# Attention kernel: PSUM banks shared out as four for maxima and two for scores

## The edit

Four banks for maxima, two for scores.

The maxima go round four banks and wait for the reduction four steps back; the scores go round two banks and wait for the exponential two chunks back. As 40 chunks a batch are even, the bank of a chunk is its number modulo two, without the ring's place. The number and the order of the instructions stay.

```diff
-        score_ps = ctx.enter_context(nc.psum_tensor("score_ps", [128, 3, 512], F32))
+        score_ps = ctx.enter_context(nc.psum_tensor("score_ps", [128, 2, 512], F32))
...
-        max_ps = ctx.enter_context(nc.psum_tensor("max_ps", [128, 3, 512], F32))
+        max_ps = ctx.enter_context(nc.psum_tensor("max_ps", [128, 4, 512], F32))
...
-                    wait(pe, exp_done, b * CHUNKS + (chunk - 2))
+                    wait(pe, exp_done, b * CHUNKS + (chunk - 1))
...
-                    bank = score_ps[:, (ring + chunk) % 3]
+                    bank = score_ps[:, chunk % 2]
...
-                    wait(pe, max_done, b * NSTEP + (k - 2))
+                    wait(pe, max_done, b * NSTEP + (k - 3))
...
-                        s = pe.matmul(max_ps[:, k % 3, n * width:n * width + width], half[:, i:8 * T:NTILE],
+                        s = pe.matmul(max_ps[:, k % 4, n * width:n * width + width], half[:, i:8 * T:NTILE],
...
-                    act.activation(probs[kind][:, 512 * n:512 * n + 512], score_ps[:, (ring + chunk) % 3],
+                    act.activation(probs[kind][:, 512 * n:512 * n + 512], score_ps[:, chunk % 2],
...
-                    src = max_ps[:, k % 3, 0:n * width].rearrange("p (n w) -> p n w", n=n)
+                    src = max_ps[:, k % 4, 0:n * width].rearrange("p (n w) -> p n w", n=n)
```

## The computation

```python
# x: (16, 512, 128), 16 heads of 8; K and V have one head, shared by all 16 query heads
n = layernorm(x)
latent = n @ Wc_down
q = (latent @ Wq_up).reshape(B, T, 16, 8)
kv = latent @ Wkv_up
k, v = kv[..., :8], kv[..., 8:]
att = einsum('bthd,bsd->bhts', q, k) / sqrt(8)
att = softmax(where(causal, att, -inf))
x = x + einsum('bhts,bsd->bthd', att, v).reshape(B, T, C) @ Wc_proj
# quantised feed-forward part on a second layer norm
s = max(act_scale, 1e-5)
x = x + (clip(round(layernorm(x) / s), -127, 127) * s) @ (ternary_weight - 1).T + bias
```

## Where the time went without the edit

| what | before |
|---|---|
| measured time, median of 3 | 698.55 us (697.48 to 699.05) |
| profiled execution, its own time | 699.03 us |
| its span | 697.3 us |
| mean granted clock of TensorE | 0.957 |
| PE busy | 602.0 us, 86% |
| DVE busy | 494.3 us, 71% |
| POOL busy | 468.5 us, 67% |
| ACT busy | 444.7 us, 64% |
| chain that ended last, by engine | PE 41%, POOL 16%, ACT 15%, issue 11%, SPq 9%, DVE 4%, DMA 3% |

### One profiled run, no edit

The page is one execution under the profiler, slowest core; times in us unless marked ns, Lnnn a source line. Parts: engine busy times, 40 slices in busy tenths (PEclk is TensorE's granted clock), DMA queues, the critical chain, the costliest instruction groups (busy, mean ns, idle before and its releaser), DMA issues.

```text
span 697.3 us, 16263 instructions
## 1 busy us (share of the span) xinstructions
PE 602.0 (86%) x4808; PEld 326.0 (47%) x4808; DVE 494.3 (71%) x1245; ACT 444.7 (64%) x894; POOL 468.5 (67%) x657
## 2 busy tenths in 40 slices
PE   1458999898997999998898989899999999998851
PEld 1224455555454555555454545455555555454330
DVE  3157867787786778787687878787979887888122
ACT  2202767776757677776568677777768686767641
POOL 7421766768687576768576776767687876757642
PEclk9995999999999999999999999999999999999985
DMA  7323040404122141404112131404131212200100
GB/s 158 86 60 103 7 124 3 128 18 111 36 67 78 20 115 22 122 20 116 34 50 80 32 114 23 124 17 116 30 101 45 71 55 48 73 17 17 33 16 15
DMA packets 83914, 43.72 MB, mean 63 GB/s; under 512 B 30672, under 2 KB 83728, under 8 KB 83728
## 3 DMA queue, kind: packets, MB, share of 16 engines
q1 hardware_dynamic: 82752, 42.34, 23.3%
q10 hardware_dynamic: 1072, 0.27, 0.2%
HBM read 8.66 MB, written 4.19 MB: 18 GB/s over the span
## 4 chain that ended last, share of the span: by engine, by line
PE 41%; POOL 16%; ACT 15%; issue 11%; SPq 9%; DVE 4%; DMA 3%; ACTq 0%; POOLq 0%; DVEq 0%
PE pv_ps L402 13%; PE max_ps L427 10%; ACT probs L538 9%; POOL probs L815 7%; PE score_ps L380 6%; SPq L290 4%; DMA q_rows<-m_parts 3%; POOL ln L784 2%; ACT z L564 2%; SPq L318 2%; PE score_ps L383 2%; PE aux_ps L473 2%; PE aux_ps L462 2%; PE aux_ps L411 1%; PE score_ps L387 1%
## 5 line engine op out<-in xcount | busy, mean ns | idle before, releaser
L625 DVE TENSOR_REDUCE neg_max<-max_ps 128x1 f32<-128x352 f32 (+15 forms) x768 | 376.2, 525 | 139.8 <-PE max_ps L427 138.5
L538 ACT ACTIVATE probs<-score_ps 128x512 f32<-128x512 f32 x640 | 344.3, 605 | 88.6 <-PE score_ps L380 68.6
L815 POOL TENSOR_SCALAR_AFFINE_SELECT probs<-probs 128x512 f32<-128x512 f32 x256 | 280.1, 1107 | 152.3 <-ACT probs L538 152.0
L427 PE MATMUL max_ps<-k_max,q_rows 104*128 104x32 bf16 (+15 forms) x1024 | 244.9, 306 | 18.6 <-DVE neg_max L625 10.2
L427 PEld LDWEIGHTS max_ps<-k_max,q_rows 104*128 104x128 bf16 x1024 | 122.7, 149 | 139.8 <-DVE neg_max L625 81.8
L402 PE MATMUL pv_ps<-probs,v_ones 128*32 128x512 f32 (+3 forms) x2048 | 182.3, 452 | 6.4 <-POOL probs L815 2.9
L380 PE MATMUL score_ps<-q_rows,k_rows 107*128 107x512 bf16 x256 | 90.5, 396 | 22.3 <-ACT probs L538 17.7
L402 PEld LDWEIGHTS pv_ps<-probs,v_ones 128*32 128x32 f32 x2048 | 47.9, 110 | 73.7 <-issue 57.6
L383 PE MATMUL score_ps<-q_rows,k_rows 107*128 107x384 bf16 x256 | 77.8, 331 | 0.3 <-ACT probs L538 0.3
L564 ACT ACTIVATE z<-x,ln 128x128 f32<-128x128 f32 x64 | 26.4, 483 | 61.4 <-POOL ln L823 61.4
L384 PE MATMUL score_ps<-q_rows,k_rows 107*128 107x128 bf16 x256 | 56.1, 219 | 0.0
(11 more groups left out here) (86 smaller groups left out, 541.3 us busy)
## 6 DMA issues: line engine op xcount, KB each, us to landing
q_rows<-q SPq DMA_DIRECT2D x144, 128.0 KB
xa<-in_L_attn_x_dram SPq DMA_DIRECT2D x16, 256.0 KB, 4.6
xr<-in_L_attn_x_dram SPq DMA_DIRECT2D x64, 64.0 KB, 2.5
out_dram<-o_sb SPq DMA_DIRECT2D x64, 64.0 KB, 2.1
k_max<-kf SPq DMA_DIRECT2D x16, 144.0 KB
k_max<-kf SPq DMA_DIRECT2D x16, 108.0 KB
q_rows<-one_hot SPq DMA_DIRECT2D x3, 512.0 KB, 6.7
q_rows<-m_parts SPq DMA_DIRECT2D x96, 8.0 KB, 2.5
```

Of the source, the lines that this page charges most:

```text
L427: s = pe.matmul(max_ps[:, k % 3, n * width:n * width + width], half[:, i:8 * T:NTILE], k_max[ring][0:K_MAX, n64, PAIR * second:PAIR * seco ...
L538: act.activation(probs[kind][:, 512 * n:512 * n + 512], score_ps[:, (ring + chunk) % 3], ACT.Exp, scale=SCALE).then_inc(exp_done, 1)
L625: dve.tensor_reduce(neg_max[:, p, tiles[0]:tiles[0] + n], src, AX_X, ALU.max, negate=True).then_inc(max_done, 1)
L815: pool.affine_select(out=v, in_=v, compare_op=ALU.is_ge, fill=0.0, base=0, pattern=[[0, 4], [1, TQ], [TQ, 8]], channel_multiplier=-1).then ...
```

## Expected

TensorE was taken to set the pace, 602.0 of 697.3 us busy. Added score waits of 14 us (0.9 us a turn, 16 turns), less 5 us given back, made plus 9 to 10 us: 708 us, range 699 to 720 us.

## Measured

Change in run time: +4.6%.

The changed kernel takes 729.0 us (726.08 to 731.49) against 698.0 us before (the median with a fourth time of 697.08 us added to the three above): ratio 1.046, with a 95% interval of 1.042 to 1.049. That is slower, as forecast, but by 31 us where 10 were forecast, and outside the range.

A forecast was written before the change was run, and what follows sets the result against it.

The forecast's parts named there:

- TensorE works in program order: On TensorE, scores, maxima and products run in program order, so a wait for any bank stops all three.
- the loss comes where ScalarE is late: Score chunks wait for the exponential two chunks back; where ScalarE is late this costs TensorE, taken as 0.9 us a turn.
- the third score and the maxima behind it move behind the wait: Where ScalarE is late, 0.39 + 0.39 us of work come after the wait: 0.78 us for TensorE, some 0.45 for ScalarE.
- two slots on the scores wait for a third exponential: Two slots later, four exponentials take 2.06 us; the next scores must wait for the third, 0.4 us more.
- the sum took matmul durations as fixed: The forecast's sum for TensorE held waits of 14 us less 5 us given back, with no clock term.
- the direct waits: Added waits of the scores for ScalarE's exponentials: 0.9 us a turn, 16 turns, 14 us.
- about in time: Exponentials elsewhere than the late slot and two slots later were said to finish about in time; no cost was given.
- the fourth bank of the maxima: Maxima wait for VectorE's reduction four steps back, not three: about 5 us given back of TensorE's 10.2 us wait.

## Looking back

### Why the prediction had the direction right and the size wrong

The kernel went from 698.0 to 729.0 us (ratio 1.046, interval 1.042 to 1.049); 708 us was forecast, with a range of 699 to 720.

The main cause is the tighter wait of the scores: a chunk of 512 score columns needs the exponential of two chunks back, not of three. With that wait alone put into the kernel before, and all banks left as they were, it took 729.6 us beside 695.5 us without (ratio 1.047). Its cost has two parts. About 12 us are TensorE's clock: with eight unused matmuls a turn in the idle time that the wait lengthens, the changed kernel took 715.2 us beside 695.5 us (ratio 1.027). The remaining 19.7 us are direct waits and what the unused matmuls themselves cost, which was 2 us (699.3 beside 697.0 us) when six of them a turn were put into the kernel before. A turn is one round of the pipeline, 37.8 us in most cases before; the late slot is the one of its twelve in which ScalarE is held up by the activations of the second layer norm.

- Right: TensorE works in program order, and the loss comes where ScalarE is late. With the tight wait kept in the other 26 of 40 chunks alone the kernel took 699.0 us beside 697.0 us (ratio 1.003). The forecast had only the late slot and the two behind it; six of the fourteen chunks left out lie at the turn's end.
- Right in kind and size: in the late slot the third score and the maxima behind it move behind the wait, and two slots on the scores wait for a third exponential. I put this at 0.85 us a turn. TensorE's idle time in the late slot went from 1.53 to 2.50 us, and the scores two slots on started 0.82 us later. That the sizes agree is partly luck: 0.45 us were forecast for the late slot and 0.4 us for what follows, and 0.57 us had come about at the next products and 0.25 us behind them. The working also had a slip: the third score and the maxima were counted as 0.39 + 0.39 = 0.78 us, but they overlap and take 0.62 us (from 325.30 to 325.92).
- Wrong, and the largest miss: the sum took matmul durations as fixed and had no term for the clock behind the longer stall. In eight of twelve turns the granted clock fell from 1.00 to 0.50, 0.4 to 1.6 us after TensorE had resumed behind it, with the same eight products at 1.08 instead of 0.64 us, and this comes where TensorE has no slack: such a turn takes about 40.4 us, one without a fall about 39. The sum over the twelve turns, 489.1 us, falls to 477.3 us when the idle time is filled. The trace before had falls of the clock too, but four of the six in these turns came ahead of the same point, where TensorE would have idled anyway, and no time was lost by them.
- Wrong in size: the direct waits were put at 0.9 us a turn. Filled turns, with the clock at full speed, take 1.1 us more on average (477.3 against 464.0 us for twelve), unfilled ones without a fall 1.0 to 1.35 us. Some 0.3 us of this come at the turn's end, which I had called "about in time": there too four exponentials run back to back, and they take 2.33 instead of 2.10 us. The parts don't act alone, either: with the wait in the late slot alone a turn with full clock grows by 0.25 us, with it everywhere else by 1.15 us.
- Wrong: 5 us were given back for the fourth bank of the maxima. TensorE's wait for VectorE ahead of the maxima did shrink, from 10.2 to 2.2 us, but with three banks and the tight wait of the scores it shrank too, to 3.3 us. In both kernels the stalled score starts 2.18 us after the layer norm's first activation; the fourth bank only makes TensorE wait there for 2.5 instead of 2.1 us. Like turns without a fall differ by at most 0.1 us. Idle time saved ahead of a later, longer wait on another engine is no time saved.

As the sum: forecast 14 us of waits, no clock, 5 us back; measured 18 to 20 us, about 12 us (some 2 us more if the unused matmuls cost here what they cost in the kernel before) and about nothing.

The Trainium skill bears on the clock: its page "TensorE: Matmul & The Clock Gate", Part 1, says that the array runs at one of two rates, 1.2 or 2.4 GHz, by how busy it has lately been. The trace agrees: the granted clock sits at 0.50 or 1.00, and windows between them span a transition. The section "HAM oscillation — how this bites in real kernels" of the same page of the Trainium skill describes a loop whose wait for data makes the next tile start at the lower rate in every iteration. Here it is a wait for an exponential, work resumes at full clock (1.00 in the window at 299.00) and falls only afterwards, and in eight turns of twelve, not in all.

What stays open: why a stall of the same length brings a fall in one turn and not in the next, and how the rest of the loss splits between waits and clock. In the two traces the span grew by 32.5 us, and 25.1 us of it lie in the twelve turns counted. No run here was made to tell.

### What to carry to other kernels

Take a buffer away only after checking the places where its reader is late, not its average: 26 of 40 waits here cost 2 us together, and all forty cost 34 us. When a change lengthens an idle time of TensorE, price not only the wait but the matmuls behind it at half clock, and look whether they lie on the path; a short filler of unused matmuls is a cheap test of that (729 to 715 us here), and in a kernel without the fault it costs a little (ratio 1.003). An idle time that is saved just ahead of another wait pays nothing. And a wait that shrinks after a change need not shrink by it: look whether it shrinks without the part of the change that was made for it.

### What the runs showed of the hardware

- How often the clock fell behind the stall, in the same place of twelve like turns, does not follow the length of the stall alone. With 1.4 to 1.5 us it fell in none (in the kernel before, eight such turns, and with the tight wait in 26 chunks, twelve). With 1.9 to 2.1 us it fell in four of ten such turns when the tight wait stood in the late slot alone, and in ten of twelve when it stood everywhere and the maxima had three banks. With 2.2 to 2.5 us, in the changed kernel, it fell in eight of twelve, and with 1.4 to 1.6 us and small waits in the slots behind it in three of twelve.
- With the wait in one slot alone, turns with a fall took 39.5 us and without 38.0 us, and its four times ranged from 704.2 to 711.6 us. A number of falls that changes from one execution to the next would give part of such a spread. The mean granted clocks fit it: 0.953 in the fastest of the four and 0.948 in the slowest, and with the wait everywhere 0.965 at 724.2 us and 0.939 at 732.1 us. But the changed kernel ranged from 726.1 us at 0.941 to 731.5 us at 0.940, so it is not the whole, and the falls of single turns are known for one execution only.
- When the clock fell ahead of the layer norm's activations, turns kept their 37.8 us: a fall costs 1.5 us, 1.1 us (in the three turns with the wait everywhere but in the late slot, where it began some 2 us after TensorE had resumed) or nothing, by where it lands.
